# Layer 1 of a two-layer graph network: ACT's copy of the ring's first two tiles, moved from the front of one step to behind the normalising of the step two later

## The chip, the cores and the metric

One core of a Trainium2 chip runs the whole program. The metric is the time of one execution in device microseconds (us), lower being better. The engines are named as the profile names them: PE (matrix products, with PEld for its weight loads), DVE (vector), ACT (scalar/activation), POOL (GpSimd, which issues the indirect gathers) and SP (which issues plain DMAs). "Group" below means four tiles of 128 rows.

## The reference

The input is 50,000 nodes with 128 features, 50,000 edges sorted by destination, and 128 features for each edge. Two layers follow each other.

```python
h = relu(layernorm(x));  x = x + L0(h, edge_attr, src, dst, ...)     # layer 0, not touched here
h = relu(layernorm(x));  x = x + L1(h, weight, bias, src, dst)       # layer 1

def L1(h, weight, bias, src, dst):
    deg  = segment_sum(ones, dst, n)
    norm = clip(deg, 1) ** -0.5
    agg  = segment_sum((h * norm)[src], dst, n) * norm
    out  = concat([h, agg], axis=1) @ weight + bias
    return out / sqrt(sum(out * out, axis=1))
```

## The kernel before

Rows are padded to 392 tiles of 128, in 98 groups of four. Layer 1 gathers, for each tile of 128 edges, the 128 rows `(h*norm)[src]` from a table in DRAM. Since edges are sorted by destination, the edges of one tile of nodes lie in a few neighbouring edge tiles, and the sum over edges is a matrix product of a 0/1 matrix `pick` (made by DVE, line 758) with two or three neighbouring gathered tiles.

**The ring.** The gathered tiles lie in `ring`, which has places for 32 tiles (eight groups) and two more behind its end. Tile t is put in place t mod 32. A sum that begins in place 30 or 31 reads on past place 31, so places 32 and 33 must hold a copy of what is in places 0 and 1. In layer 1 ACT makes that copy, once per lap of the ring, that is once for every eight groups: `repeat_first` (line 1207 on) waits for the gather of the group that fills places 0 to 3 and copies two tiles in one instruction (line 1210). It counts up `o_again`.

**The order of the work** is written out by hand. Every engine runs steps s = 0, 1, 2, ..., and in step s it does its parts of several groups: `grp(i, u, lag)` gives group s - lag (a negative lag is a later group), where u = s mod 8. Each engine runs its own list in order, and semaphores tie the lists together. Eight steps are one lap.

- POOL (`fetch1`, line 504 for the gathers, line 518 for the copy of indices): for group g it waits until the sums of group g - 6 are done (`o_seg`, since the places are reused), copies the indices of group g + 1 and issues four gathers.
- DVE in step s: adds the bias for group s - 6 (line 842), makes `pick` for group s (line 758, waits for the sums of s - 2), normalises half of group s - 2 (line 861), empties `hT` of group s - 4 (line 871), the reciprocal of the norms (line 878) and the output (line 884) of group s - 7.
- PE in step s: the output products of group s - 5 (line 959, waits for `hT` of DVE and `aT` of ACT), the transposes of group s - 3 (lines 1073 and 1075, wait for `agg` and `h`), and the sums of group s - 1 (line 995). The sums wait for the gathers of group s + 1 (`r_in`), and, in the step with u = 7, for the copy of the lap that begins with group s + 1 (`o_again`).
- ACT in step s (`layer1_step` of the scalar block, lines 1212 to 1261): if group s + 3 begins a lap (u = 5), the copy of the ring's first tiles; then `agg` of group s - 2 (line 1224, waits for its sums), the DMA of the output of group s - 8 (line 1231), the other half of the normalising of group s - 2 (line 1238), the squares of group s - 6 (line 1247), `aT` of group s - 4 (line 1256) and the square root of group s - 6 (line 1261).
- SP loads the rows of x, seven groups ahead at most; it waits for outputs of DVE (line 494).

PE's wait for the copy stands in its list in the step with u = 7, and is not changed:

```python
if isinstance(n, int):
    pe.wait_ge(S["o_again"], min(n + REACH - 1, GROUPS - 1) // 8 + 1)
elif eighth(u, 2 - REACH) == 0:                    # REACH is 3, so u is 7
    pe.wait_ge(S["o_again"], i + (u + REACH - 2) // 8 + 1)
```

Of the kernel before, what the change touches and what calls it, by code (L numbers as in the profile page):

```python
# [21 lines left out]
REACH = 3  # L22
# [10 lines left out]
def gnn_kernel(nc: bass.Bass, x, edgeT, srcT, dstT, dst_cur, dst_next, dst_first, group_tile_in, tile_no_in,  # L33
# [13 lines left out]
    def rows4(t, g):  # L47

        return t[bass.ds(g * (T * P), T * P), :].rearrange("(j p) f -> p j f", p=P)

    ctx = ExitStack()
    with ctx:
# [3 lines left out]
        def sem(name):  # L56
            return ctx.enter_context(nc.semaphore(name))
# [119 lines left out]
        S = {n: sem(n) for n in names}  # L177

        def need(eng, s, value):

            if isinstance(value, int) and value <= 0:
                return
            eng.wait_ge(s, value)
# [13 lines left out]
        def grp(i, u, lag):  # L197

            g = i * U + (u - lag)
            if isinstance(g, int) and not 0 <= g < GROUPS:  # L200
                return None
            return g, (u - lag) % 4, i * (U // 4) + (u - lag) // 4

        def eighth(u, lag):

            return (u - lag) % 8
# [899 lines left out]
        def _(act):  # L1106
# [100 lines left out]
            def repeat_first(r_in, value):  # L1207

                act.wait_ge(r_in, value)
                A(ring[:, RING:, :], ring[:, 0:SPAN - 1, :], ACT.Copy).then_inc(S["o_again"], 1)  # L1210

            def layer1_step(i, u):
                g = grp(i, u, -3)
                if g and eighth(u, -3) == 0:
                    g, slot, r = g
                    repeat_first(S[f"r_in{slot}"], 64 * (r + 1))
                n = grp(i, u, 2)
                if n:
                    n, slot, r = n

                    act.wait_ge(S["o_seg"], n + 1)
                    need(act, S["o_tp"], n - 1)
                    for j in range(T):
                        ins = A(agg[:, slot % 2, j, :], bank[4 + slot % 2][:, j * D:(j + 1) * D], ACT.Copy,  # L1224
                                scale=norm1[:, bass.ds(n * T + j, 1)])
                    ins.then_inc(S["o_agg"], 1)
                n = grp(i, u, 8)
                if n:
                    n, slot, r = n
                    act.wait_ge(S["o_y"], n + 1)  # L1230
                    act.dma_start(rows4(out, n), x1[:, slot, :, :]).then_inc(S[f"y_out{slot}"], 16)
                n = grp(i, u, 2)
                if n:
                    n, slot, r = n

                    act.wait_ge(S[f"xx_in{slot}"], 16 * (r + 1))
                    for j in range(T // 2, T):
                        ins = A(h[:, slot, j, :], xb[:, eighth(u, 2), j, :], ACT.Identity,
                                bias=nb1[:, bass.ds(n * T + j, 1)], scale=rstd1[:, bass.ds(n * T + j, 1)])
                    ins.then_inc(S["o_h"], 1)  # L1240
                n = grp(i, u, 6)
                if n:
                    n, slot, r = n
                    act.wait_ge(S["o_sum"], n + 1)
                    need(act, S["o_inv"], n - 3)
                    for j in range(T):
                        ins = A(junk[:, j, :], x1[:, slot, j, :], ACT.Square,  # L1247
                                accum_out=ss[:, slot, j:j + 1])
                    ins.then_inc(S["o_sq"], 1)
                n = grp(i, u, 4)  # L1250
                if n:
                    n, slot, r = n

                    act.wait_ge(S["o_tp"], n + 1)
                    need(act, S["o_mm"], n - 1)
                    A(aT[:, slot % 2, :], bank[slot % 2][:, :], ACT.Copy).then_inc(S["o_aT"], 1)
                n = grp(i, u, 6)
                if n:
                    n, slot, r = n
                    act.wait_ge(S["o_sq"], n + 1)  # L1260
                    A(nrm[:, slot, :], ss[:, slot, :], ACT.Sqrt).then_inc(S["o_nrm"], 1)

            for k in range(4):
                act.wait_ge(S[f"x1_out{k}"], 16 * LAPS[k])
                act.wait_ge(S[f"t1_out{k}"], 16 * LAPS[k])
            repeat_first(S["r_in0"], 64)
            rounds(act, layer1_step, 8)

            for k in range(4):
# [50 lines left out]
```

## Time and profile before

| what | value |
|---|---|
| time, median of 3 runs | 1665.79 us (1663.82 to 1666.05) |
| time of the profiled execution | 1670.68 us |
| span of the profiled execution | 1668.9 us |
| first index copy and last gather of layer 1 on POOL | 1067.95 us, 1625.27 us |
| PE busy | 1422.1 us, 85% |
| DVE busy | 1266.6 us, 76% |
| ACT busy | 1051.1 us, 63% |
| POOL busy | 855.8 us, 51% |

The span runs from the first to the last instruction; the 1.8 us by which the execution's time is longer lie around it. POOL is busy only in the two gathering layers, so its share of the span says little: what counts is whether it has a pause inside layer 1. PE's share of 85% also mixes the stages. A releaser called "issue" stands for idle time in which the profile shows nothing that the engine waited for.

### The profile page before, as it was taken

What the parts mean: (1) busy time and instruction counts of PE and PEld (TensorE: products, weight loads), DVE (VectorE), ACT (ScalarE), POOL (GpSimd) and SP (SyncE); (2) the same over time, 40 slices, a digit from 0 to 9 for tenths busy, and PEclk for the clock granted to TensorE, in tenths of its full rate; (3) what the DMA queues carried; (4) which work ended last, traced back from release to release, by engine and by line L of the source; (5) the groups of instructions that cost most, each with busy time, mean ns of one, the idle gap of its engine ahead of it and who ended that gap; (6) DMA issues with size and microseconds to landing.
All of it is one profiled execution on the core that took longest, in us unless ns stands there. A gap on an engine that the chain in (4) does not pass through costs nothing.

```text
span 1668.9 us, 43429 instructions
## 1 busy us (share of the span) xinstructions
PE 1422.1 (85%) x9646; PEld 1146.7 (69%) x9647; DVE 1266.6 (76%) x4517; ACT 1051.1 (63%) x3570; POOL 855.8 (51%) x984
## 2 busy tenths in 40 slices
PE   7997999999977888888888888158898888888888
PEld 4554777777755666566566566158898888888888
DVE  7778877777775788788888888438777777777877
ACT  0000888888863777777777778426567666666666
POOL 0000000000007888777888786377777777777870
PEclk9998999999998999999999999689998989898999
DMA  3000465555527999999999999514444444444543
GB/s 101 0 0 0 134 165 162 161 158 162 164 83 213 267 291 277 284 292 285 290 292 287 290 276 289 158 52 139 133 140 138 134 132 136 133 138 133 147 136 96
DMA packets 455614, 286.50 MB, mean 172 GB/s; under 512 B 27111, under 2 KB 430320, under 8 KB 455506
## 3 DMA queue, kind: packets, MB, share of 16 engines
q1 hardware_dynamic: 223442, 130.76, 27.1%
q10 hardware_dynamic: 206976, 102.99, 21.0%
q0 software_dynamic: 25088, 51.63, 11.9%
q14 instruction: 79, 0.65, 0.1%
q8 instruction: 29, 0.48, 0.1%
HBM read 182.31 MB, written 102.96 MB: 171 GB/s over the span
## 4 chain that ended last, share of the span: by engine, by line
PE 55%; POOL 18%; issue 15%; DVE 5%; DMA 3%; ACT 2%; ACTq 1%; POOLq 0%; DVEq 0%; SPq 0%
PE bank L959 18%; PE bank L915 17%; POOL gath L504 14%; PE bank L995 11%; PE bank L1073 3%; PE bank L1075 3%; PE bank L937 3%; PE bank L954 2%; POOL idx L518 2%; POOL ring L504 2%; DMA gath<-table,idx 2%; ACT h L1192 1%; DVE pick L758 1%; DVE v L791 1%; ACT ring L1175 0%
## 5 line engine op out<-in xcount | busy, mean ns | idle before, releaser
L995 PEld LDWEIGHTS bank<-ring,pick 128*128 128x128 f32 x3344 | 406.9, 199 | 127.9 <-issue 127.8
L995 PE MATMUL bank<-ring,pick 128*128 x3344 | 430.0, 284 | 55.8 <-DMA ring<-table,idx 31.8
L504 POOL DMA_INDIRECT gath<-table,idx x392 | 398.6, 1017 | 106.0 <-issue 91.1
L504 POOL DMA_INDIRECT ring<-table,idx x392 | 396.0, 1010 | 106.4 <-issue 94.7
L758 DVE TENSOR_TENSOR pick<-iota,rel 128x512 f32<-128x512 f32 x418 | 270.3, 689 | 110.5 <-PE bank L995 85.9
L518 POOL COPY idx<-src_use 128x4 int32 (+1 forms) x196 | 61.1, 312 | 557.8 <-issue 501.3
L915 PE MATMUL bank<-high_hot,low_hot 128*128 128x196 bf16 x1568 | 299.2, 355 | 13.8 <-DVE high_hot L610 13.8
L915 PEld LDWEIGHTS bank<-high_hot,low_hot 128*128 128x128 bf16 x1568 | 173.5, 117 | 111.1 <-DVE high_hot L610 33.8
L959 PE MATMUL bank<-w,hT 128*128 128x128 f32 x784 | 166.1, 296 | 84.3 <-issue 71.3
L959 PEld LDWEIGHTS bank<-w,hT 128*128 128x128 f32 x784 | 129.9, 208 | 88.5 <-issue 84.0
L1224 ACT ACTIVATE agg<-bank,norm 128x128 f32<-128x128 f32 x392 | 111.9, 370 | 116.6 <-PE bank L995 116.6
L610 DVE TENSOR_TENSOR low_hot<-count,digits 128x1024 bf16<-128x1024 f16 x196 | 135.7, 692 | 47.0 <-PE bank L915 29.9
L1163 ACT ACTIVATE q<-ya,rinv 128x128 f32<-128x128 f32 x392 | 125.3, 391 | 62.7 <-ACT h L1192 53.4
L1192 ACT ACTIVATE h<-x,bi,sc 128x128 f32<-128x128 f32 x392 | 161.4, 494 | 4.6 <-DVE x L804 2.9
L791 DVE SCALAR_TENSOR_TENSOR v<-bank,rn,q 128x128 f32<-128x128 f32 x392 | 110.3, 343 | 70.6 <-issue 32.1
L959 PE MATMUL bank<-w,aT 128*128 128x128 f32 x784 | 163.4, 293 | 0.0
L1140 ACT ACTIVATE h<-xb,nb,rs 128x128 f32<-128x128 f32 x392 | 160.6, 488 | 0.0
L1024 PE MATMUL bank<-gath,ident 128*128 128x512 f32 x196 | 110.2, 644 | 58.8 <-DMA gath<-table,idx 56.5
L1175 ACT ACTIVATE ring<-bank,gath 128x128 f32<-128x128 f32 x418 | 117.5, 363 | 66.2 <-PE bank L1024 64.5
L959 PEld LDWEIGHTS bank<-w,aT 128*128 128x128 f32 x784 | 130.7, 209 | 0.0
L1247 ACT ACTIVATE junk<-x 128x128 f32<-128x128 f32 x392 | 115.4, 302 | 2.3 <-DVE x L842 2.3
L959 PE MATMUL bank<-we,edge 128*128 128x128 f32 x784 | 115.2, 291 | 0.0
(106 smaller groups left out, 2167.9 us busy)
## 6 DMA issues: line engine op xcount, KB each, us to landing
xb<-in_x SPq DMA_DIRECT2D x196, 256.0 KB, 2.9
table<-ya ACTq DMA_DIRECT2D x98, 258.0 KB, 3.3
ya<-table SPq DMA_DIRECT2D x98, 258.0 KB
edge<-in_edgeT SPq DMA_DIRECT2D x98, 256.0 KB
x_dram<-x ACTq DMA_DIRECT2D x98, 256.0 KB
table<-h ACTq DMA_DIRECT2D x98, 256.0 KB
xb<-x_dram SPq DMA_DIRECT2D x98, 256.0 KB
out<-x ACTq DMA_DIRECT2D x98, 256.0 KB
```

Of the source, the lines that this page charges most:

```text
L504: pool.indirect_dma_start(out=dst, out_offset=None, in_=table, in_offset=bass.IndirectOffsetOnAxis(ap=col, axis=0)).then_inc(landed, 16)
L610: ins = V.tensor_tensor(hot[:, slot % 2, :, :], count4[:, 0:size, :], digits[:, part, at].unsqueeze(1).to_broadcast([P, size, T]), ALU.is_ ...
L758: return V.tensor_tensor(pick[:, par, first:first + size, :], iota[:, 0:P].unsqueeze(1).to_broadcast([P, size, P]), rel_flat[:, bass.ds(n ...
L791: ins = V.scalar_tensor_tensor(v[:, j, :], bank[2 + slot % 2][:, j * D:(j + 1) * D], rn[:, bass.ds(n * T + j, 1)], q[:, slot % 2, j, :], A ...
L915: ins = mm(bank[2 + k][:, half * HIGH:(half + 1) * HIGH], low_hot[:, slot % 2, half * P:(half + 1) * P, j], high_hot[:, slot % 2, :, j], s ...
L959: ins = mm(out_bank[:, j * D:(j + 1) * D], rows[:, j * P:(j + 1) * P], w, start=b is None and j == 0 and w is pairs[0][1], stop=True, skip ...
L995: return mm(out_bank[:, j * D:(j + 1) * D], pick[:, par, k * T + j, :], ring_flat[:, k * D:][:, bass.ds(place[j], D)], start=j == 0 and k ...
L1140: ins = A(h[:, slot, j, :], xb[:, eighth(u, 2), j, :], ACT.Relu, bias=nb[:, slot, j:j + 1], scale=rs[:, slot, j:j + 1])
L1163: ins = A(q[:, slot % 2, j, :], ya[:, slot, j, 0:D], ACT.Relu, scale=rinv[:, bass.ds(n * T + j, 1)])
L1175: ins = A(ring[:, place, :], edge_bank(slot)[:, j * D:(j + 1) * D], ACT.Relu, scale=gath[:, eighth(u, 1), j, D:D + 1])
L1192: ins = A(h[:, slot, j, :], x1[:, slot, j, :], ACT.Relu, bias=bi1[:, slot, j:j + 1], scale=sc1[:, slot, j:j + 1])
L1247: ins = A(junk[:, j, :], x1[:, slot, j, :], ACT.Square, accum_out=ss[:, slot, j:j + 1])
```

## The change

The call of `repeat_first` leaves the front of ACT's step and stands behind the normalising (line 1238), ahead of the squares (line 1247). Its lag changes from -3 to 2 - REACH = -1. So the copy for the lap that begins with group g is made in step g - 1 (u = 7) where it was made in step g - 3 (u = 5). It waits for the same gathers. The copy for the first lap, ahead of all steps, stays. Nothing else in the program differs.

```diff
             def layer1_step(i, u):
-                g = grp(i, u, -3)
-                if g and eighth(u, -3) == 0:
-                    g, slot, r = g
-                    repeat_first(S[f"r_in{slot}"], 64 * (r + 1))
                 n = grp(i, u, 2)
...
                         ins = A(h[:, slot, j, :], xb[:, eighth(u, 2), j, :], ACT.Identity,
                                 bias=nb1[:, bass.ds(n * T + j, 1)], scale=rstd1[:, bass.ds(n * T + j, 1)])
                     ins.then_inc(S["o_h"], 1)
+                g = grp(i, u, 2 - REACH)
+                if g and eighth(u, 2 - REACH) == 0:
+                    g, slot, r = g
+                    repeat_first(S[f"r_in{slot}"], 64 * (r + 1))
                 n = grp(i, u, 6)
```

## Rows read from the trace of the kernel before

**Rows 1.** Waits of layer 1, 1090 to 1669: total us, times, longest us.

```profile
ACT ring L1210 <- DMA ring<-table,idx: 103.1, 12, 16.6
...
PE bank L959 <- issue: 71.3, 12, 7.3
...
POOL idx L518 <- PE bank L995: 24.8, 10, 3.3
...
POOL idx L518 <- issue: 1.2, 1, 1.2
```

**Rows 2.** Timeline of one lap's end: start us, us, engine, line, [idle before].

```profile
1248.68 1.95 PE L995 MATMUL bank<-ring,pick 128*128 x16
...
1251.27 1.02 POOL L504 DMA_INDIRECT ring<-table,idx  x1 [0.30 <-issue]
...
1253.90 0.42 ACT L1210 ACTIVATE ring<-ring 128x256 f32<-128x256 f32 x1 [8.36 <-DMA ring<-table,idx]
...
1257.16 0.59 ACT L1256 ACTIVATE aT<-bank 128x512 f32<-128x512 f32 x1
...
1257.85 0.77 PE L959 MATMUL bank<-w,hT 128*128 128x128 f32 x2 [7.22 <-issue]
...
1263.10 2.40 PE L995 MATMUL bank<-ring,pick 128*128 x16
...
1265.77 0.62 POOL L518 COPY idx<-src_use 128x4 int32 x1 [3.23 <-PE bank L995]
```

**Rows 3.** Chain of layer 1 in time: PE's output products, before and after a stall.

```profile
1237.29 1.79 PE bank L959 x16
1241.74 1.79 PE bank L959 x16
...
1257.85 3.75 PE bank L959 x16
```

**Rows 4.** POOL's index copies at its first and last waits, and its last gather.

```profile
1126.63 0.65 POOL L518 COPY idx<-src_use 128x4 int32<-128x4 int32 x1 [1.19 <-issue]
...
1172.40 0.51 POOL L518 COPY idx<-src_use 128x4 int32 x1 [2.29 <-PE bank L995]
...
1588.02 0.62 POOL L518 COPY idx<-src_use 128x4 int32 x1 [1.31 <-PE bank L995]
...
1625.27 0.94 POOL L504 DMA_INDIRECT ring<-table,idx  x1 [0.30 <-issue]
```

**Rows 5.** Early layer 1, where PE waits for each group's gathers: POOL, then DVE.

```profile
1088.62 0.20 POOL L518 COPY idx<-src_use 128x4 int32<-128x4 int32 x1
...
1094.12 0.19 POOL L518 COPY idx<-src_use 128x4 int32<-128x4 int32 x1
...
1098.25 1.13 POOL L504 DMA_INDIRECT ring<-table,idx  x1 [0.30 <-issue]
1099.38 0.42 POOL L518 COPY idx<-src_use 128x4 int32<-128x4 int32 x1
...
1097.87 1.90 DVE L758 TENSOR_TENSOR pick<-iota,rel 128x512 f32<-128x512 f32 x3 [3.46 <-PE bank L995]
```

**Rows 6.** The last gathers' landing and the third sums from the end.

```profile
1620.21 1.01 POOL L504 DMA_INDIRECT ring<-table,idx  x1 [0.30 <-issue]
...
1622.78 0.42 ACT L1210 ACTIVATE ring<-ring 128x256 f32<-128x256 f32 x1 [8.29 <-DMA ring<-table,idx]
...
1641.21 1.95 PE L995 MATMUL bank<-ring,pick 128*128 x16
```

**Rows 7.** Stretches: us, PE, PEld, DVE, ACT, POOL busy (x), PEclk, DMA share, GB/s.

```profile
1094.00:1105.00 11.00, 8.09 (x65) 7.33 (x65) 5.24 (x13) 2.89 (x9) 8.83 (x12) 1.00 0.19 49
1257.80:1265.20 7.40, 7.35 (x39) 7.38 (x40) 2.01 (x6) 3.58 (x17) 3.83 (x4) 0.58 0.41 115
```

**Rows 8.** DVE's four output instructions and the gather that begins among them.

```profile
1272.62 1.14 DVE L884 SCALAR_TENSOR_TENSOR x<-x,inv,xb 128x128 f32<-128x128 f32 x4
1273.24 1.07 POOL L504 DMA_INDIRECT ring<-table,idx  x1 [0.30 <-issue]
```

**Rows 9.** POOL's slowest group without a wait, start to start.

```profile
1188.92 0.19 POOL L518 COPY idx<-src_use 128x4 int32 x1
...
1194.94 0.34 POOL L518 COPY idx<-src_use 128x4 int32 x1
```

## The prediction

> **What bounds the kernel now.** Only layer 1 is touched, so I read its stretch alone. The table of waits comes first [rows 1]: ACT stands 103.1 us in 12 waits ahead of the copy, for gathers. PE stands 71.3 us in 12 waits ahead of its output products, put down to "issue". POOL stands 24.8 us in 10 waits for PE's sums. Three engines wait as often as the ring goes round, which asks for one cause.
>
> The timeline of one lap's end gives the order [rows 2]. POOL ends the last gather that the copy waits for at 1251.27 + 1.02 = 1252.29; the copy begins at 1253.90, when the rows have landed, after 8.36 us in which ACT did nothing. Behind the copy ACT does all that had been queued: `aT` ends at 1257.75, and 0.10 us later PE begins its output products, after 7.22 us idle. So "issue" is `aT` here, late because it stands behind the copy. PE's next sums begin at 1263.10 and POOL, which may not reuse ring places before them, resumes at 1265.77 after 3.23 us. The copy asks for group s + 3 while PE in that step needs only group s + 1: PE is held for gathers that it doesn't need yet.
>
> PE's pace is in the chain in order of time [rows 3]: the same products come 4.45 us apart (1237.29, 1241.74) when nothing holds them, and after the stall they take 3.75 us in place of 1.79. In the stretch of that one step (7.4 us) the granted clock averages 0.58 [rows 7], so mostly the lower of the two levels, 1.2 GHz, after an engine that had been idle. A lap of PE is thus 7 x 4.45 + 7.4 + 7.2 = 45.8 us. POOL's laps, from the first wait named for PE to the last, are (1588.02 - 1172.40) / 9 = 46.2 us [rows 4]. PE, held by the copy, sets the lap; POOL's part without waits is, with the nine later waits of the ten (24.8 - 2.29 = 22.5), (415.6 - 22.5) / 72 groups = 5.46 us a group, 43.7 a lap [rows 1, 4].
>
> **The change, part by part.**
>
> *The wait at the front goes.* Two steps later the copy needs group s + 1, which PE's sums of the same step wait for anyhow. Without the stall PE needs 8 x 4.45 = 35.6 us a lap against POOL's 43.7, so POOL sets the pace. A gather of group g needs the sums of g - 6, which need the gathers of g - 4: about three groups (16 us) of lead less some 5 for landing and sums. POOL then has nothing to wait for. That removes 24.8 + 1.2 = 26.0 us from POOL's list [rows 1], the 1.2 being the pause at 1126.63 [rows 4].
>
> *The copy's new place.* Its 0.42 us stay. It stands behind `agg`, the output's DMA and the normalising, which are no longer behind it. Behind it now are the squares, `aT` and the square root (some 2 us); PE needs that `aT` only after its sums, 1.95 us. PE's sums wait for the copy: 0.42 us plus a signal, say 0.5 us a lap. This is free while PE has 43.7 - 35.6 = 8 us of slack; were that cover gone, it would cost 12 x 0.5 = 6 us. On ACT's own DMA queue only the order against the copy changes, by less than it waits now; SP's and POOL's lists are not edited.
>
> *Pace of POOL.* Where PE followed the gathers already, early in the layer, the start-to-start time of POOL's index copies is 5.50 us (1088.62 to 1094.12) and 5.26 us (1094.12 to 1099.38) [rows 5]. There DVE's `pick` (from 1097.87) overlaps the fourth gather, which takes 1.13 us instead of 0.94, and the index copy, 0.42 instead of 0.20. A POOL instruction that begins during a `pick` is held. Synchronous running sets where that falls: bounds are 5.26 and, since DVE then never rests, the 5.46 of now. I take 5.40, nearer to 5.46 because early in the layer DVE did not yet do its output work. From the pause at 1126.63 the gathers of 87 groups are left (11 to 97), so 87 x 0.06 = 5 us gained, between 0 and 17.
>
> The output instructions of DVE hold POOL little here: the gather that begins among them takes 1.07 us, 0.13 over 0.94 [rows 8]. The Trainium skill (SBUF — State Buffer, "SBUF: two separate sides") has a stricter rule: a DVE instruction with two SBUF inputs, or in a 2-port mode, and a GpSimd instruction lock each other out for a whole instruction. By that rule each group could lose one whole output instruction, 1.14 / 4 = 0.29 us, or 87 x 0.29 = 25 us in all, and the sum below would end near 1647; the row shows less than half of that in one gather.
>
> *The tail.* POOL ends at 1626.21 [rows 4]. The copy's gathers ended at 1620.21 + 1.01 = 1621.22 and it began at 1622.78, so landing takes 1.56 us [rows 6] and the last group is there at 1627.8. The third sums from the end (group 95), which wait for that group, begin at 1641.21 only [rows 6], since the last copy at 1622.78 held PE once more. With PE following the gathers they begin at the landing: 13.4 us, less 0.1 for the signal, 13.3 gained. What comes after them, about 27.7 us to the end of the span, stays.
>
> *Sum.* 26.0 + 5 + 13.3 = 44.3 us off the profiled execution's 1670.7 gives 1626.4. That execution is 4.9 us over the median of the runs, 1665.8; against the median the forecast is **1621.5 us**. Taking 17 for the pace gives 1609.5; taking 0 for pace and tail gives 1639.8.
>
> **The rivals.**
>
> *PE stays behind at the end (POOL's waits go, the tail does not shorten).* For it: wide groups with a third product a tile make some steps longer than 4.45 us. Against it: 8 us of slack a lap. Time: 1639.8.
>
> *The clock.* PE will pause about 0.9 us in each step. If such a pause lowered the clock, a step would take 7.4 in place of 4.45 us. Two such steps a lap are hidden (2 x 2.95 = 5.9 of some 7 us of slack); with three the lap is 8 x 4.45 + 3 x 2.95 + 0.5 = 45.0 us and PE sets it: (46.2 - 45.0) x 87 / 8 = 13 us gained, 1653. Against it: from 1094 to 1105 PE was busy 8.09 of 11 us with pauses between its groups, and the granted clock stayed at 1.00, the 2.4 GHz level [rows 7].
>
> *The wait only moves.* The copy still waits for gathers, and now stands two steps later with PE waiting directly for it. If POOL's waits had another cause than ACT's late `aT`, they would return in full: 1665.8, no change. Against it: the chain of times in rows 2 leaves a tenth of a microsecond between `aT` and PE.
>
> *Slower: POOL is held in every group.* Running in step with DVE could put the start of a gather into a `pick` each time. The slowest group that had no wait took 1194.94 - 1188.92 = 6.02 us [rows 9]. At that pace in each of 87 groups POOL needs 523.7 us where it now has 499.6 (1126.63 to 1626.21): 24 slower, less the tail's 13, 11 us slower, 1676. It decides from (499.6 + 13.3) / 87 = 5.90 us a group on. Against it: the early groups that ran in step took 5.26 and 5.50 us [rows 5].
>
> **How the numbers follow.** Forecast 0.78; tail unchanged 0.08; clock 0.06; the wait only moves 0.03; POOL held in every group 0.05. The time is that of the likeliest. The range takes its unknowns, 1609.5 to 1639.8, with a few us for the runs' own spread: 1606 to 1641, which holds the first two cases. A measurement of this kernel tells about 0.2% (3.3 us) from no change. Faster by more than that: 0.78 + 0.08 + 0.06 = 0.92; within: 0.03; slower: 0.05.
>
> **What would show it.** Right: ACT's wait at the copy falls from some 8 us to about 1 or 2; PE's 12 pauses ahead of its output products vanish and short ones ahead of the sums, for gathers, take their place; no index copy of POOL waits for PE; index copies follow each other every 5.3 to 5.5 us; the copy of the last lap comes behind the normalising, and the third sums from the end begin about 2 us after POOL's last gather. Wrong: POOL still waiting for PE once a lap, index copies 5.9 us apart, or PE's granted clock low in most laps.

## The result and the profile after

The changed kernel takes 1627.5 us (median of 4 runs, 1626.7 to 1628.6) against 1665.4 us: a ratio of 0.9776, 95% interval 0.9764 to 0.9788, 37.9 us faster. The forecast was 1621.5 us, the range 1606 to 1641.

The chain of work that ended last has changed its owner in layer 1. These are its shares of that stretch by line, before (1090 to 1669) and after (1090 to 1625):

```profile
by line: PE bank L959 33.8%; PE bank L995 30.8%; issue 10.5%; PE bank L1073 8.1%; PE bank L1075 7.6%; POOL ring L504 2.5%; DVE hT L871 1.4%; DVE h L861 1.1%; DMA ring<-table,idx 0.9%; DVE pick L758 0.6%; DVE x L884 0.5%; ACT junk L1247 0.2%
...
by line: POOL ring L504 53.6%; issue 31.0%; POOL idx L518 6.7%; PE bank L959 1.8%; DMA ring<-table,idx 1.4%; PE bank L995 1.4%; POOLq L183 0.8%; DVE x L884 0.5%; PE bank L1073 0.4%; PE bank L1075 0.4%; POOLq L518 0.3%; DVE hT L871 0.3%; ACT
```

PE's four lines had 80% of it and now have 4%; POOL's gathers and index copies have 60%. The chain after has no piece ahead of 1000 us, so shares of the whole span do not compare.

The waits of layer 1 after, 1090 to 1625 (total us, times, longest us), answer to [rows 1]:

```profile
PEld bank L995 <- issue: 52.7, 51, 1.9
PE bank L995 <- issue: 30.9, 31, 1.5
...
ACT ring L1210 <- DMA ring<-table,idx: 11.8, 12, 1.7
PE bank L995 <- ACT ring L1210: 8.7, 9, 1.6
PE bank L959 <- issue: 5.7, 11, 0.6
```

ACT's 103.1 us ahead of the copy are 11.8. PE's 71.3 us ahead of its output products are 5.7, none over 0.6. In their place PE and its weight loads have many short pauses ahead of the sums, none over 1.9; the profile names no releaser for most of them. And no line says any more that POOL's index copy waits for PE: its 24.8 us are gone.

One new place of the copy, in the timeline after (start us, us, engine, line, idle before):

```profile
1285.25 0.88 ACT L1234 ACTIVATE h<-xb,nb,rstd 128x128 f32<-128x128 f32 x2
...
1286.77 0.42 ACT L1210 ACTIVATE ring<-ring 128x256 f32<-128x256 f32 x1 [0.64 <-DMA ring<-table,idx]
...
1287.32 2.05 PE L995 MATMUL bank<-ring,pick 128*128 x16 [0.27 <-ACT ring L1210]
...
1288.26 0.57 ACT L1256 ACTIVATE aT<-bank 128x512 f32<-128x512 f32 x1
```

ACT waits 0.64 us for the gathers that PE needs too, the copy takes 0.42, and PE's sums begin 0.13 us after it ends. `aT` ends at 1288.83, before PE has finished those sums at 1289.37.

PE now pauses in more than half of its steps (46 of the 77 from 1172 to 1590), and its clock does not fall. Stretches after (us, PE, PEld, DVE, ACT, POOL busy, granted clock, DMA share, GB/s); the second answers to the slow step in [rows 7]:

```profile
1172.00:1590.00 418.00, 377.68 (x3137) 355.71 (x3136) 330.10 (x856) 289.74 (x1242) 334.66 (x384) 1.00 0.53 145
1257.80:1265.20 7.40, 6.10 (x53) 5.64 (x52) 5.63 (x16) 5.13 (x23) 6.15 (x8) 1.00 0.60 158
```

The ends of POOL's list and the last three sums, in the timeline after, answer to [rows 4, 6]:

```profile
1062.78 0.43 POOL L518 COPY idx<-src_use 128x4 int32<-128x4 int32 x2 [31.23 <-DMA table<-h]
...
1120.66 0.50 POOL L518 COPY idx<-src_use 128x4 int32<-128x4 int32 x1
...
1593.66 0.94 POOL L504 DMA_INDIRECT ring<-table,idx  x1 [0.30 <-issue]
...
1596.73 2.05 PE L995 MATMUL bank<-ring,pick 128*128 x16
1601.65 1.95 PE L995 MATMUL bank<-ring,pick 128*128 x16
1606.10 1.95 PE L995 MATMUL bank<-ring,pick 128*128 x16
```

POOL's layer 1, from its first index copy to the end of its last gather, takes 1594.60 - 1062.78 = 531.8 us; it took 1626.21 - 1067.95 = 558.3. That is 26.4 us. From there to the end of the span it is 1624.9 - 1594.6 = 30.3 us; it was 1668.9 - 1626.2 = 42.7. That is 12.4 us. Together 38.8 us, which agrees with the 37.9 of the medians. The two profiled executions differ by 44.0 us, because layer 1 began 5.2 us later in that of before; no instruction ahead of layer 1 differs, and this is not counted.

### The profile page after: what moved, and what is told of

It reads as the page before. It is cut to its first block and busy times, and to the rows that moved or that the text cites. A ratio compares the mean times of both kernels' runs of the same rounds, so it can differ in the third digit from the quotient of the medians.

```text
span 1624.9 us, 43429 instructions
## 1 busy us (share of the span) xinstructions
PE 1426.2 (88%) x9646; PEld 1127.5 (69%) x9647; DVE 1265.2 (78%) x4517; ACT 1053.8 (65%) x3570; POOL 849.6 (52%) x984
## 5 line engine op out<-in xcount | busy, mean ns | idle before, releaser
L504 POOL DMA_INDIRECT ring<-table,idx x392 | 388.8, 992 | 106.0 <-issue 91.1
L518 POOL COPY idx<-src_use 128x4 int32 (+1 forms) x196 | 64.8, 331 | 532.6 <-issue 500.3
L959 PE MATMUL bank<-w,hT 128*128 128x128 f32 x784 | 156.5, 281 | 7.6 <-issue 5.7
L1175 ACT ACTIVATE ring<-bank,gath 128x128 f32<-128x128 f32 x418 | 116.9, 361 | 54.1 <-PE bank L1024 53.8
L959 PE MATMUL bank<-w,aT 128*128 128x128 f32 x784 | 151.6, 275 | 0.0
L959 PEld LDWEIGHTS bank<-w,hT 128*128 128x128 f32 x784 | 118.6, 191 | 16.1 <-issue 12.4
L959 PEld LDWEIGHTS bank<-w,aT 128*128 128x128 f32 x784 | 119.0, 192 | 0.0
```

Of the source, the lines that this page charges most:

```text
L504: pool.indirect_dma_start(out=dst, out_offset=None, in_=table, in_offset=bass.IndirectOffsetOnAxis(ap=col, axis=0)).then_inc(landed, 16)
L959: ins = mm(out_bank[:, j * D:(j + 1) * D], rows[:, j * P:(j + 1) * P], w, start=b is None and j == 0 and w is pairs[0][1], stop=True, skip ...
L1175: ins = A(ring[:, place, :], edge_bank(slot)[:, j * D:(j + 1) * D], ACT.Relu, scale=gath[:, eighth(u, 1), j, D:D + 1])
```

## The experiments

Each is compared as a ratio to the kernel before, measured on the same chip beside it (its median there was 1668.3 us for the first four and 1666.4 us for the last two). The change's own ratio is 0.9776.

**Half of the change: the place in the step without the two steps.** The changed kernel with the lag of before.

```diff
-                g = grp(i, u, 2 - REACH)
-                if g and eighth(u, 2 - REACH) == 0:
+                g = grp(i, u, -3)
+                if g and eighth(u, -3) == 0:
```

> The copy stays in the step with u = 5 (it waits for the gathers of group s + 3), but stands behind the normalising. My theory: ACT's late aT holds PE, and the length of that stall is what counts. Behind the copy only the squares and aT are left (1.9 us instead of 3.9), so PE's stall falls by 2 us, from some 7.2 to 5.2 us; PE's lap falls from 46.2 to 44 us, about POOL's own 43.7, and the time by some 20 to 25 us, to 1640 to 1646. Rival A, the place in the step counts for nothing and only the two steps do: 1665. Rival B, the place does all of it: 1627.

Measured: 1647.3 us, ratio 0.9873 (0.9857 to 0.989), 21 us faster than before. Its waits of layer 1 (total us, times, longest us):

```profile
ACT ring L1210 <- DMA ring<-table,idx: 69.2, 12, 10.4
...
PE bank L959 <- issue: 53.8, 12, 5.5
...
POOL idx L518 <- PE bank L995: 8.6, 9, 1.4
```

PE's stall falls from 71.3 / 12 = 5.9 us to 53.8 / 12 = 4.5 us on average and POOL's waits from 24.8 to 8.6 us. The gain is within the 20 to 25 us that were expected; the time is a little over the 1640 to 1646, on a chip where the kernel before is slower too. So the place alone gives over half of the gain, by shortening what stands behind the copy: both rivals fall. Here a shorter stall on PE means shorter waits on POOL; the experiment with one step, below, shows that the stall's length is not all that counts. Two rows of PE and one of POOL, for the comparison there:

```profile
1250.37 0.77 PE L959 MATMUL bank<-w,hT 128*128 128x128 f32 x2 [5.49 <-issue]
...
1255.62 1.97 PE L995 MATMUL bank<-ring,pick 128*128 x16
...
1257.87 0.61 POOL L518 COPY idx<-src_use 128x4 int32 x1 [1.17 <-PE bank L995]
```

**The other half: two steps later, at the front of the step.**

```diff
-                g = grp(i, u, -3)
-                if g and eighth(u, -3) == 0:
+                g = grp(i, u, 2 - REACH)
+                if g and eighth(u, 2 - REACH) == 0:
```

(in the kernel before, where the call stands at the front)

> The copy goes to the step with u = 7 but stays at the front of it, so agg, the normalising, the squares and aT all stand behind it. My theory: PE is held about 2 us a lap by aT, which lies inside its 8 us of slack a lap; POOL has no waits for PE and the time is that of the change, 1627 to 1630. Rival B, the place in the step does all: 1665. Rival C, PE sets the pace since the change: 12 x 2 us more, 1651.

Measured: 1628.1 us, ratio 0.9768 (0.9743 to 0.9793): the same as the change. Its waits show what the front costs and that it costs nothing in the end:

```profile
ACT ring L1210 <- DMA ring<-table,idx: 47.7, 12, 4.7
...
PE bank L959 <- ACT aT L1256: 14.7, 10, 1.5
```

ACT stands four times as long ahead of the copy as in the change (47.7 to 11.8 us) and PE waits up to 1.5 us a lap for `aT`; POOL does not wait for PE. The move by two steps alone is worth all of the gain. The two halves do not add up, since POOL without waits has nothing more to gain from either.

**One step later instead of two.** The changed kernel with the lag -2.

```diff
-                g = grp(i, u, 2 - REACH)
-                if g and eighth(u, 2 - REACH) == 0:
+                g = grp(i, u, -2)
+                if g and eighth(u, -2) == 0:
```

> The copy stands behind the normalising in the step with u = 6, so it waits for the gathers of group s + 2, one group (5.4 us) more than PE needs. My theory: PE stalls 3 to 5 us once a lap and its next step may run at the lower clock; both lie inside the slack of 8 us, so POOL waits for PE never or by less than 1 us a lap, but PE has not caught up at the end: 5 us in the tail, 1630 to 1635. Rival, each step that the copy is moved brings the same: half way between e1 and the change, about 1634 to 1646, with POOL's waits half of those before.

Measured: 1635.2 us, ratio 0.9806 (0.979 to 0.9823), at the upper end of what was expected; the rival's range held it as well, so the time does not decide between them. Two of the stalls in PE's timeline, one lap apart, with the sums behind the first and the index copy that needs them, then POOL's two ends and the last sums:

```profile
1248.20 0.76 PE L959 MATMUL bank<-w,hT 128*128 128x128 f32 x2 [5.45 <-ACT aT L1256]
...
1252.64 1.95 PE L995 MATMUL bank<-ring,pick 128*128 x16
...
1260.04 0.48 POOL L518 COPY idx<-src_use 128x4 int32 x1
...
1291.64 0.77 PE L959 MATMUL bank<-w,hT 128*128 128x128 f32 x2 [5.44 <-ACT aT L1256]
...
1065.45 0.44 POOL L518 COPY idx<-src_use 128x4 int32<-128x4 int32 x2 [31.79 <-DMA table<-h]
...
1596.32 0.95 POOL L504 DMA_INDIRECT ring<-table,idx  x1 [0.30 <-issue]
...
1613.72 1.95 PE L995 MATMUL bank<-ring,pick 128*128 x16
```

PE stalls 5.4 us in these laps, as long as with the place alone (5.49 us at 1250.37 there), and yet POOL's layer 1 takes 1597.27 - 1065.45 = 531.8 us, to a tenth what it takes in the change. So the stall's length alone does not decide. By the lists, POOL has two more groups to gather behind those that the copy waits for before it needs the sums that the stall holds up; with the copy one step later it has three. The rows agree: with the place alone these sums end at 1257.59 and POOL has stood for them, here they end at 1254.59, 5.4 us before POOL comes to them. What is lost against the change is in the tail: the last sums begin 16.5 us after POOL's last gather (1613.72 to 1597.27) where in the change it is 11.5 (1606.10 to 1594.60). The rival that each step brings the same share falls by the waits, because POOL's waits are not halved but gone.

**A longer wait on PE's path.** The changed kernel, with two more ACT instructions for which PE's sums wait.

```diff
                 A(ring[:, RING:, :], ring[:, 0:SPAN - 1, :], ACT.Copy).then_inc(S["o_again"], 1)
+                A(gath[:, 4:8, :, :], gath[:, 0:4, :, :], ACT.Copy).then_inc(S["o_again"], 1)
+                A(ya[:, :, :, :], gath[:, 0:4, :, :], ACT.Copy).then_inc(S["o_again"], 1)
...
-                        pe.wait_ge(S["o_again"], i + (u + REACH - 2) // 8 + 1)
+                        pe.wait_ge(S["o_again"], i * 3 + 3 * ((u + REACH - 2) // 8 + 1))
```

> The changed kernel with two more ACT copies of 2064 elements behind the ring's copy, for which PE's sums wait as well: some 3 us more on PE's path once a lap. The output stays the same. My theory: POOL sets the pace, PE's slack of 8 us a lap hides it, and only the last lap shows 2 to 3 us in the tail: 1628 to 1631. Rival C, PE sets the pace since the change: 12 x 3 = 36 us more, 1663.

Measured: 1635.5 us, ratio 0.9808 (0.9791 to 0.9824): 0.0032 of 1668, some 5 us, over the change, where 2 to 3 had been expected. From its groups by line (busy us, mean ns) and its waits:

```profile
L1211 ACT ACTIVATE gath<-gath 128x2064 f32<-128x2064 f32 x12 | 22.9, 1908 | 0.0
L1212 ACT ACTIVATE ya<-gath 128x2064 f32<-128x2064 f32 x12 | 22.9, 1908 | 0.0
```

```profile
PE bank L995 <- ACT ya L1212: 50.2, 12, 5.0
...
PE bank L995 <- issue: 2.2, 5, 0.9
```

The two instructions take 3.8 us, not 3, and PE waits 50.2 us in all for them, where in the change it waited 8.7 for the ring's copy. Its other pauses ahead of the sums fall from 30.9 to 2.2 us, so part of the delay only takes their place. POOL's layer 1 takes 533.1 us (1064.22 to 1597.28), 1.2 more than in the change; the tail is 5.0 us longer (16.5 for 11.5). So 1.2 + 5.0 = 6.2 us come through: PE does not set the pace of the changed kernel. Whether POOL does is asked by the next two experiments.

**POOL's own list shortened.** The changed kernel, with one index copy for two groups.

```diff
+                nc.gpsimd.tensor_copy(idx1[:, at:at + 2, :],
+                                      src_use[:, bass.ds(g * T, 2 * T)].rearrange("p (k j) -> p k j", j=T)).then_inc(
...
-                if g:
+                if g and u % 2 == 0:
...
-                    need(pool, S["o_seg"], g - 5)
+                    need(pool, S["o_seg"], g - 4)
```

> The changed kernel in which POOL in layer 1 copies the indices of two groups with one instruction, once for two groups, and waits for PE's sums once for both (a lead of one group less). The output stays the same. My theory: POOL sets the pace of layer 1 with 5.45 us a group; an index copy takes 0.385 us on average in the changed kernel and 0.16 us of pause follow, so 0.27 us a group go: 87 x 0.27 = 24 us, a ratio to the kernel before of about 0.963. If POOL's instructions are only held by pick at other places instead, half of that: 0.970. If PE or ACT set the pace: no gain, 0.978.

Measured: 1619.5 us, ratio 0.9721 (0.9705 to 0.9737). It beats the change by 0.0055 of 1665, about 9 us, and POOL's layer 1 takes 523.5 us (1065.48 to 1588.99), 8.3 less. That is a third of what I expected and near the second possibility. POOL's groups by line in the changed kernel, 1090 to its end (busy us, mean ns, idle before):

```profile
L504 POOL DMA_INDIRECT ring<-table,idx x372 | 369.6, 994 | 100.5 <-issue 86.8 <-POOL idx L518 13.1 <-DMA ring<-table,idx 0.6
L518 POOL COPY idx<-src_use 128x4 int32 (+1 forms) x91 | 35.2, 387 | 0.5
```

and in this kernel:

```profile
L505 POOL DMA_INDIRECT ring<-table,idx x373 | 376.9, 1011 | 107.4 <-issue 99.4 <-PE bank L1003 3.4 <-POOL idx L552 3.1
L552 POOL COPY idx<-src_use 128x8 int32 (+1 forms) x45 | 14.6, 324 | 0.1
```

The copies fall by 20.6 us as they should. But the gathers take 7.3 us more, one gather more among them, and the pauses ahead of them grow by 6.9 us: a gather behind a copy begins 0.16 us after it, behind another gather 0.30, so leaving out a copy does not save its pause. Against what was expected, the pause was mis-sized, and the gathers take longer, 1011 for 994 ns on average.

**DVE's `pick` cut short.** The changed kernel, with one `pick` instruction of 128 elements where there were two or three of 512.

```diff
-                    picks(n, third, slot % 2, S["o_pick"])
+                    V.tensor_tensor(pick[:, slot % 2, 0, :], iota[:, 0:P],
+                                    rel_flat[:, bass.ds(n * (SPAN * T), 1)].to_broadcast([P, P]),
+                                    ALU.is_equal).then_inc(S["o_pick"], 1)
```

> The changed kernel with DVE's two or three pick instructions of 512 elements in layer 1 cut to one of 128; most of the 0/1 matrices keep old values, so the sums of layer 1 are left out in effect, while every gather, product and wait stays. My theory: pick holds POOL's instructions, which makes 5.45 us a group out of 5.08; without it the pace falls to 5.1 to 5.2 us, 87 x 0.3 = 26 us less, a ratio of 0.959 to 0.965. Rival: POOL's own work makes the pace; 0.978 as in the changed kernel.

Measured: 1600.3 us, ratio 0.9608 (0.9586 to 0.963). POOL's layer 1 takes 502.7 us (1063.42 to 1566.14), 29.1 less than in the change. POOL's two ends, and its groups:

```profile
1063.42 0.43 POOL L518 COPY idx<-src_use 128x4 int32<-128x4 int32 x2 [34.91 <-DMA table<-h]
...
1565.20 0.94 POOL L504 DMA_INDIRECT ring<-table,idx  x1 [0.30 <-issue]
...
L504 POOL DMA_INDIRECT ring<-table,idx x372 | 356.1, 957 | 100.3 <-issue 85.7 <-POOL idx L518 13.1 <-DMA ring<-table,idx 1.5
L518 POOL COPY idx<-src_use 128x4 int32 (+1 forms) x91 | 20.0, 220 | 0.4
```

POOL has the same instructions as in the change; the index copy takes 220 instead of 387 ns and the gather 957 instead of 994. Both are held by `pick`: 91 x 0.167 + 372 x 0.037 = 29 us. The rival, that POOL's own work alone makes the pace, falls. And POOL sets the pace of the changed kernel: its list shortens by 29.1 us and the whole by 0.0168 of 1665, 28 us.

## Why the prediction was right, and where it was off

- *What held the kernel.* ACT's early wait delayed `aT`, that held PE, and PE held POOL. Right: with less work behind the copy PE's stall and POOL's waits both shrink, and two steps later both are gone. The stall and the waits are not in proportion, though: one step later PE still stalls 5.4 us and POOL waits for nothing. What decides is the stall against the groups that POOL has left to gather, which the prediction named only for the changed kernel.
- *POOL's waits, 26.0 us.* Right: POOL's layer 1 is 26.4 us shorter, and nothing in its list waits for PE.
- *The copy's new place, 0.5 us a lap, hidden.* Right, with much to spare: 50.2 us of waits put there cost POOL's layer 1 1.2 us and the tail 5.0.
- *The pace of POOL, 5 us.* This is the term that was mis-sized. From the index copy at 1120.66 on (it answers to the one at 1126.63 before), 87 groups take 1594.60 - 1120.66 = 473.9 us, 5.45 us each, where the forecast had 5.40 and before it was 5.46 without the waits. I leaned on the early groups that follow their gathers, where `pick` met the fourth gather; in the settled state it meets the index copy in about every second group. Two successive groups after, the `pick` and the index copy of each:

```profile
1273.53 1.29 DVE L758 TENSOR_TENSOR pick<-iota,rel 128x512 f32<-128x512 f32 x2 [1.75 <-PE bank L995]
1274.25 0.62 POOL L518 COPY idx<-src_use 128x4 int32 x1
1278.31 1.29 DVE L758 TENSOR_TENSOR pick<-iota,rel 128x512 f32<-128x512 f32 x2 [0.51 <-PE bank L995]
1279.82 0.19 POOL L518 COPY idx<-src_use 128x4 int32 x1
```

  The copy that begins 0.72 us into `pick` takes 0.62 us, the one behind `pick` 0.19. Its mean rose to 387 ns. But the gathers' mean fell as much, as the groups before, 1090 to the end, show:

```profile
L504 POOL DMA_INDIRECT ring<-table,idx x375 | 379.9, 1013 | 101.8 <-issue 90.4 <-POOL idx L518 6.5 <-PE bank L995 3.7
L518 POOL COPY idx<-src_use 128x4 int32 (+1 forms) x92 | 28.3, 307 | 26.4 <-PE bank L995 24.8 <-issue 1.2
```

  91 copies by 80 ns more is 7.3 us, 372 gathers by 19 ns less is 7.1. So the holding by `pick` moved from the gathers to the copies and did not shrink, and the value at the other bound, no gain, was the right one.
- *The tail, 13.3 us.* Nearly right: 12.4. The third sums from the end begin 2.1 us after POOL's last gather ends, where 1.66 (the landing and a signal) had been worked out.
- *The sum.* 44.3 forecast, 26.4 + 12.4 = 38.8 found in layer 1, 37.9 in the medians: the 5 us of the pace and about 1 of the tail are the error.
- *Rivals.* The clock never fell in the steady part (1.00 from 1172 to 1590), with PE pausing in more than half of its steps. Longer stalls are another matter: in the same stretch it averaged 0.91 before and 0.94 with the stalls of 5.4 us of the experiment with one step. The wait did not just move. POOL was not held in every group: 5.45 us, not 5.90. PE was not behind at the end; the time given for that rival, 1639.8, had also left out the 5 us of the pace.
- *The rule that was weighed.* By the Trainium skill (SBUF — State Buffer, "SBUF: two separate sides") a DVE instruction with two SBUF inputs locks out a GpSimd instruction that reads SBUF. The runs agree for `pick`: nearly all that begins inside one of its instructions is held until that instruction ends (46 of 49 index copies and 52 of 53 gathers, last section). For the output instructions, which have two SBUF inputs as well, they show little: with `pick` cut short and the output instructions whole, a group takes (1566.14 - 1063.42) / 98 = 5.13 us, and a group without any holding took 5.07 before (from 1083.55, below, to 1088.62 in [rows 5]):

```profile
1083.55 0.19 POOL L518 COPY idx<-src_use 128x4 int32<-128x4 int32 x1
```

  So all that is left of holding is 0.06 us a group, not 0.29.

## What to carry to other kernels

A wait for something that is needed later should stand in an engine's list as late as its user allows: what is queued behind it pays, not the instruction itself. A stall on an engine costs nothing as long as the engine that sets the pace has enough lead; here PE could lose 4 to 5 us in each lap of 44 us and little but the last lap showed it, while the same stall with one group less of lead (the place alone) made POOL wait 8.6 us in all. When a stall is removed, ask which engine sets the pace then, and measure its list without waits, since that is the floor.

## What the runs showed that was not expected

`pick` is two or three instructions in a row, one behind the other about every 0.6 us. A POOL instruction that begins inside one of them is held until that one ends, and not until the whole `pick` does. Counted in the trace after, from 1120.66 on: of 49 index copies held so, 46 end 0.04 us behind the end of the instruction in which they began; of 53 gathers, 52 end 0.81 to 0.85 us behind it. The first of three `pick` instructions alone, and the gather that begins in it:

```profile
1512.74 0.69 DVE L758 TENSOR_TENSOR pick<-iota,rel 128x512 f32<-128x512 f32 x1 [2.56 <-PE bank L995]
1513.01 1.27 POOL L504 DMA_INDIRECT ring<-table,idx  x1 [0.16 <-POOL idx L518]
```

The gather ends at 1514.28, 0.85 us behind the end of that instruction at 1513.43, while the third `pick` instruction still runs. The longest of the few exceptions is an index copy held by all three:

```profile
1517.53 1.89 DVE L758 TENSOR_TENSOR pick<-iota,rel 128x512 f32<-128x512 f32 x3
1518.02 1.43 POOL L518 COPY idx<-src_use 128x4 int32 x1
```

`pick` ends at 1519.42 and the index copy, 0.19 us when nothing holds it, at 1519.45. Why these few are held longer is open.

Over layer 1 this holding is worth 29 us, more than the 26.4 us by which the change itself shortened POOL's list. It is open how it could be avoided with the whole `pick`: no other order of DVE's work was tried.
